# Indirect transfers issued one at a time, and layer 1's weighing in later units of its attention

## What was changed

Before, an indirect transfer was issued as soon as GpSimd was free, and all transfers of a stage counted up one semaphore (one for each batch and expert choice in the gathers). After, GpSimd waits before each transfer until the one before it has landed, in both scatters and both gathers. The lists `SCATTERS` and `GATHERS` say how many may be under way, one in each stage; each list of signals so has one entry. In layer 1's attention the weighing (`dve_combine`), the gate and the closing multiplication move to later units of VectorE, one group of them ahead of unit 15, and the tanh to later steps of ScalarE. The output rows of the chunks 1 and 2 are now copied out of PSUM as those of chunk 0 were, and multiplied later.

```diff
+SCATTERS, GATHERS = (1, 1), (1, 1)
...
-    scattered = [dma(f"scattered{L}") for L in range(2)]
+    scattered = [[dma(f"scattered{L}_{i}") for i in range(SCATTERS[L])] for L in range(2)]
...
-    picked = [dma(f"picked{i}") for i in range(6)]
+    picked = [[dma(f"picked{i}_{n}") for n in range(GATHERS[i >= 2])] for i in range(6)]
...
             for t in range(NT):
-                scattered[L].by(gpsimd.indirect_dma_start(
+                n, i = divmod(k * NT + t, len(scattered[L]))
+                signal = scattered[L][i]
+                if n > 0:
+                    gpsimd.wait_ge(signal.sem, signal.at(n))
+                signal.by(gpsimd.indirect_dma_start(
...
-    def pool_gather(L, k, b, target, signal):
+    def pool_gather(L, k, b, target, signals):
         for t in range(b * TPB, (b + 1) * TPB):
-            signal.by(gpsimd.indirect_dma_start(
+            n, i = divmod(t - b * TPB, len(signals))
+            if n > 0:
+                gpsimd.wait_ge(signals[i].sem, signals[i].at(n))
+            signals[i].by(gpsimd.indirect_dma_start(
...
-            act_heads(A, range(B), {14: [lambda: gate(0)], 16: [lambda: gate(1)], 24: [lambda: gate(2)], 27: [lambda: gate(3)]})
+            act_heads(A, range(B), {22: [lambda: gate(0)], 24: [lambda: gate(1)], 37: [lambda: gate(2)], 39: [lambda: gate(3)]})
...
-    def dve_heads(A, batches, beside):
+    def dve_heads(A, batches, beside, ahead={}):
...
+            for step in ahead.get(u, ()):
+                step()
             bank = take()
             vector.wait_ge(pv_done.sem, pv_done.at(done))
...
-        if A.general or c == 0:
+        if A.general or c <= 2:
...
-        vector.wait_ge(heads_read.sem, heads_read.at(5 * NC if A.general else 6))
+        vector.wait_ge(heads_read.sem, heads_read.at(5 * NC if A.general else 6 + 5 * c))
...
-                4: [lambda: dve_combine(0)], 5: [lambda: dve_combine(1)], 6: [lambda: dve_gate1(0)],
-                7: [lambda: dve_gate1(1), lambda: dve_finish_copied(A, 0)], 8: [lambda: dve_combine(2)],
-                9: [lambda: dve_combine(3)], 10: [lambda: dve_gate1(2)], 11: [lambda: dve_gate1(3)]})
+                7: [lambda: dve_combine(0)], 8: [lambda: dve_combine(1)], 9: [lambda: dve_gate1(0)],
+                10: [lambda: dve_gate1(1), lambda: dve_finish_copied(A, 0), lambda: dve_finish_copied(A, 1)],
+                13: [lambda: dve_combine(2)], 14: [lambda: dve_combine(3), lambda: dve_gate1(2)]},
+                {15: [lambda: dve_finish_copied(A, 2), lambda: dve_gate1(3)]})
```

More of the change, by code:

```diff
@@ L296, in build @@
              projected]
-    every += x_in + [router_in, qkv_in] + weights_in + experts_in + zeroed + scattered + rows_in + y_stored + picked
+    every += x_in + [router_in, qkv_in] + weights_in + experts_in + zeroed + rows_in + y_stored + sum(scattered + picked, [])
     N_WEIGHTS = [4, 15]
@@ L387, in pool @@
         gpsimd.wait_ge(xnT_made.sem, xnT_made.at(NC))
-        gpsimd.wait_ge(scattered[0].sem, scattered[0].at(NT))
+        for signal in scattered[0]:
+            gpsimd.wait_ge(signal.sem, signal.at(NT // len(scattered[0])))
         for i in range(2):
@@ L405, in pool @@
             gpsimd.wait_ge(pads_made.sem, t)
-        gpsimd.wait_ge(scattered[1].sem, scattered[1].at(2 * NT))
+        for signal in scattered[1]:
+            gpsimd.wait_ge(signal.sem, signal.at(2 * NT // len(scattered[1])))
         for i in range(2):
@@ L465, in load_rows @@
                 rows[:, g % 2, 0:m, :], routed_x[L][b0 * P:(b0 + m) * P, :].rearrange("(k p) d -> p k d", p=P)))
-        sync.wait_ge(scattered[L].sem, scattered[L].at(NT * (L + 1)))
+        for signal in scattered[L]:
+            sync.wait_ge(signal.sem, signal.at(NT * (L + 1) // len(scattered[L])))
         load_rows(0)
@@ L1031, in act_tanh0 @@
     def act_tanh0(c):
-        scalar.wait_ge(picked[c // 2].sem, picked[c // 2].at(TPB))
+        for signal in picked[c // 2]:
+            scalar.wait_ge(signal.sem, signal.at(TPB // GATHERS[0]))
         tanh_made.by(scalar.activation(ffn[:, part(c), :], xn[:, part(c), :], ACT.Tanh, scale=0.5))
@@ L1531, in dve_combine @@
         for k, (source, weight) in enumerate(((picked1, weight1), (xn, weight2))):
-            vector.wait_ge(picked[2 + 2 * (c // 2) + k].sem, picked[2 + 2 * (c // 2) + k].at(TPB))
+            for signal in picked[2 + 2 * (c // 2) + k]:
+                vector.wait_ge(signal.sem, signal.at(TPB // GATHERS[1]))
             if last is not None:
```

## The program it belongs to

```python
x = L0_attn_x
xn = _layernorm(x)
s = attention0(xn)                     # one head, causal, relu
g = _silu(ffn0(xn))                    # y[expert_idx, row]: the top expert of 8
x = x + s * g
xn = _layernorm(x)
s = attention1(xn)                     # 16 heads of 8
g = _silu(ffn1(xn))                    # out = sum of weight * y over the top 2 of 8, + 0.1 * shared
x = x + s * g
```

## Where the time went without the edit

| what | us |
|---|---|
| time, median of 3 runs (433.05 to 434.94) | 434.24 |
| profiled execution, its own time | 433.97 |
| span of that execution in the trace | 432.6 |
| TensorE busy | 371.4 (86%) |
| VectorE busy | 230.0 (53%) |
| ScalarE busy | 227.5 (53%) |
| GpSimd busy | 98.8 (23%) |
| load of a group of routed rows, median from issue to landing | 3.1 |
| layer 1's last gather starts at | 365.73 |
| transpose of the last unit of heads starts at | 423.19 |

### Profiler output for the unedited kernel

The page is one execution under the profiler, slowest core; times in us unless marked ns, Lnnn a source line. Parts: engine busy times, 40 slices in busy tenths (PEclk is TensorE's granted clock), DMA queues, the critical chain, the costliest instruction groups (busy, mean ns, idle before and its releaser), DMA issues.

```text
span 432.6 us, 8305 instructions
## 1 busy us (share of the span) xinstructions
PE 371.4 (86%) x2685; PEld 247.0 (57%) x2685; DVE 230.0 (53%) x583; ACT 227.5 (53%) x479; POOL 98.8 (23%) x123
## 2 busy tenths in 40 slices
PE   1979859999795899789996899999987999999982
PEld 0747749999574453345665899999971122222211
DVE  5586435643567928587687344443431235694613
ACT  2345525555456467512110355555548888888780
POOL 5027400000373001777400000000006777000000
PEclk9998999999999699999999899999999999999996
DMA  7999501111691200111200012212101212010001
GB/s 217 298 255 255 150 24 50 52 44 51 201 278 27 98 2 3 52 50 55 86 2 0 26 52 74 76 49 66 53 27 55 55 52 54 2 48 2 27 1 30
DMA packets 40650, 32.39 MB, mean 75 GB/s; under 512 B 4246, under 2 KB 34584, under 8 KB 40602
## 3 DMA queue, kind: packets, MB, share of 16 engines
q1 hardware_dynamic: 36378, 25.23, 20.4%
q0 software_dynamic: 3072, 6.30, 4.8%
q10 hardware_dynamic: 1152, 0.27, 0.3%
HBM read 19.46 MB, written 12.32 MB: 73 GB/s over the span
## 4 chain that ended last, share of the span: by engine, by line
PE 70%; ACT 12%; DVE 11%; issue 4%; DMA 1%; ACTq 1%; DVEq 0%
PE psum L553 15%; PE psum L562 13%; PE psum L796 10%; ACT share L1090 9%; PE psum L588 4%; DVE found L1481 4%; PE psum L726 3%; PE psum L606 3%; PE psum L744 2%; PE psum L735 2%; PE psum L667 2%; PE psum L597 2%; PE psum L821 2%; PE psum L518 2%; PE psum L541 2%
## 5 line engine op out<-in xcount | busy, mean ns | idle before, releaser
L1000 ACT ACTIVATE hidden<-psum,b 128x128 f32<-128x128 f32 x248 | 70.9, 369 | 77.3 <-PE psum L553 77.3
L1090 ACT ACTIVATE share<-psum 128x1024 f32<-128x1024 f32 x80 | 77.5, 1021 | 16.6 <-PE psum L796 16.5
L553 PE MATMUL psum<-rowsT,w_block 128*128 128x128 f32 x496 | 69.2, 284 | 4.5 <-DVE w_block L1369 3.2
L562 PE MATMUL psum<-w_all,hidden 128*128 x496 | 67.4, 279 | 1.9 <-ACT hidden L1000 1.2
L553 PEld LDWEIGHTS psum<-rowsT,w_block 128*128 128x128 f32 x496 | 61.2, 195 | 10.0 <-issue 4.4
L341 POOL DMA_INDIRECT routed_x<-xn,slots x48 | 46.9, 977 | 73.5 <-DVE slots L1289 59.5
L562 PEld LDWEIGHTS psum<-w_all,hidden 128*128 128x128 f32 x496 | 60.6, 192 | 2.5 <-issue 2.5
L796 PE MATMUL psum<-qp,kp 32*128 32x512 f32 x320 | 45.6, 639 | 10.2 <-ACT share L1090 8.7
L347 POOL DMA_INDIRECT xn<-routed_y,slots x32 | 31.1, 973 | 74.0 <-DMA routed_y<-y_rows 64.6
L1481 DVE TENSOR_REDUCE found<-psum 128x8 f32<-128x1024 f32 x32 | 37.7, 1219 | 11.4 <-PE psum L726 10.4
L821 PE MATMUL psum<-share,va 128*32 128x512 f32 x320 | 42.6, 605 | 1.1 <-ACT share L1090 1.1
(11 more groups left out here) (171 smaller groups left out, 458.1 us busy)
## 6 DMA issues: line engine op xcount, KB each, us to landing
w_all<-L_W SPq DMA_DIRECT2D x2, 2048.0 KB, 11.6
routed_x<-zeros SPq DMA_DIRECT2D x14, 256.0 KB, 5.0
rows<-routed_x SPq DMA_DIRECT2D x14, 256.0 KB, 3.1
routed_y<-y_rows SPq DMA_DIRECT2D x14, 256.0 KB, 2.4
x<-L_attn_x SPq DMA_DIRECT2D x4, 256.0 KB, 4.1
y<-x SPq DMA_DIRECT2D x4, 256.0 KB, 2.4
routed_x<-xn,slots POOLq DMA_INDIRECT x48, 2.2
kp<-L_b SPq DMA_DIRECT2D x1, 512.0 KB, 7.4
```

Source lines behind the costliest of these rows:

```text
L553: last = tensor.matmul(banks[2 + b % 2][:, j * P:(j + 1) * P], w1_block[:, b % 2, j * P:(j + 1) * P], rowsT[:, g % 2, k * P:(k + 1) * P], ...
L562: last = tensor.matmul(banks[4 + b % 4][:, 0:D], hidden[:, b % 3, j, :], w2_all[:, bass.ds(value[b], 1), j, :].rearrange("p o d -> p (o d) ...
L1000: last = scalar.activation(hidden[:, b % 3, j, :], banks[2 + b % 2][:, j * P:(j + 1) * P], func, bias=b1[:, L, bass.ds(e, 1), j:j + 1].rea ...
L1090: p_made.by(scalar.activation(exps[:, n % N_EXPS, 2 * half:2 * half + 2, :].rearrange("p r k -> p (r k)"), pairs[k % 3], ACT.Exp))
```

## A guess before measuring

It took TensorE's chain and GpSimd's queue of indirect transfers, mostly hidden behind it, as the bounds. 434 + 11 (layer 0's scatter) + 22 (its gather) + 13 (layer 1's scatter) + 5 (layer 1's end) = 485 us, between 471 and 504.

## Measured

New time over old: 1.1674, so slower.

The changed kernel takes 509.08 us (median of 10 runs, 504.66 to 513.01) against 435.04 us for the kernel before in the same comparison. The ratio is 1.1674, 95% interval [1.1626, 1.1721]: slower by 74 us. The ratio goes by the means of the fast runs, so it leaves out the one run of 513.01 us, which counts as slow. The profiled execution took 505.52 us and spans 504.1 us in the trace, near the low end of the runs.

The account below looks back on a forecast made before the run.

Parts of the forecast that it names:

- The other way that had been named: All stages: a lone transfer lands at GpSimd's 0.97 us end, cadence near 1.3 us, time 434 us; within 0.5%: chance 0.02.
- three stages pay: Layer 0's scatter +11 us, layer 0's gather +20 and +2 for loads beside it, layer 1's scatter +13.
- layer 1's gather stays nearly hidden: Layer 1's gather: ends some 45 us later, near 413 us on the old axis; weighing moved to unit 13 almost hides it.
- the moved work adds about 5 us at the end: Layer 1's attention: gate and multiplications just before and after the last units, whose transpose starts at 423.2 us: +5 us.
- +11, +22 and +13 us: Delays forecast at layer 0's first expert transpose, layer 0's gather with loads beside it, and layer 1's first expert transpose.
- the spacing was estimated at 2.4 us for scatters and 2.7 us for gathers: All four stages: cadence once each transfer waits for the one before to land, in place of 1.27 us.
- the median time to landing: Indirect transfers: landing taken as 2.2 us after the start for scatters, 2.6 us for gathers.
- 2 us had been allowed for the loads of the experts' weights: Layer 0's gather: loads of layer 1's experts run beside the first gathers and may slow them, +2 us.
- only the exposed part of a stage counts: Layer 1's scatter: last start 211.0 to 246.0 us, but rows in at 251.3 against a transpose at 238.2: only +13.
- the sum: Whole kernel: 434 + 11 + 22 + 13 + 5 = 485 us.

## Afterwards

### Why the prediction was right in kind and wrong in size

The main cause of the 74 us, shown: GpSimd's wait for each landing puts the whole latency of an indirect transfer between two starts. With the waits alone taken out of the changed kernel it took 439.5 us, so they cost 70 of the 74 us; with two transfers allowed under way it took 446.4 us, so the cost is the exposed landing and not the wait instruction. The other way that had been named (a lone transfer lands as GpSimd's 0.97 us end, and the time stays) fell: a lone scatter landed 2.23 us after its start.

- That the change would be clearly slower, and in which stages, held. It was forecast that three stages pay (layer 0's scatter and gather, layer 1's scatter), that layer 1's gather stays nearly hidden, and that the moved work adds about 5 us at the end. The traces show 67 of 71.5 us in these three stages and 5.3 us from the first gather of layer 1 to the end; the moved work without the waits costs 4 us (ratio 1.0087 [1.0049, 1.0124]).
- The steps that failed are the three sizes: +11, +22 and +13 us were forecast for layer 0's scatter, layer 0's gather and layer 1's scatter, and +18.5, +29.0 and +19.7 came. First, the spacing was estimated at 2.4 us for scatters and 2.7 us for gathers; it was 2.50 (2.23 to the landing and 0.27 to the next start) and about 2.78. Behind the landing the estimate had allowed 0.2 and 0.1 us to the next start. Over 15 and 31 steps of the scatters that is 1.5 and 3.1 us, over 14 steps of the gather 1.1; the gather's 15th step has no wait before it and took 1.26 us, 1.4 less than forecast.
- Second, and larger, the median time to landing was used for all transfers of a stage. In layer 0's scatter five of the first eight steps took 2.93 to 5.21 us, 6.2 us more in sum than at 2.5. In layer 0's gather the first two took 6.30 and 6.87 us, 7.6 us more than at 2.78, where 2 us had been allowed for the loads of the experts' weights; the other slow steps add 1.5 us. In layer 1's scatter three steps took 4.40, 2.98 and 3.86 us, 3.7 us more.
- The trace of the kernel before already held the largest of these. The 2.6 us used for the gathers is a median over two stages: the sixteen transfers of layer 0's gather alone took 2.5 to 6.8 us to land, median 5.4, while the queue, which did not wait, started one every 1.26 us and so hid it.
- The runs show the reason for it: with layer 1's expert weights loaded only after layer 0's gather the first gaps fell to 2.78 us, and the kernel took 497.0 us in place of 509.1. For layer 0's scatter the writes of zeros explain a part: without them beside it the third step took 2.50 us, against 3.5 to 5.2 in four traces with them, while the time, 506.1 us, does not differ beyond the intervals.
- Of the three slow steps of layer 1's scatter, where 8% of the DMA engines' time was used (250 to 273 us), that of 2.98 us is no slow transfer: it landed after 2.24 us, and 0.74 us passed before the next start in place of 0.27, where the code has one more wait, for the slots of the second expert choice. In the other two steps one packet of the DMA queue that the profile calls "q8 instruction" was moved, which holds for every other step over 2.6 us of this scatter in the four traces that issue it one at a time; but four steps of 2.50 to 2.51 us have one as well, and whether it is the cause was not tried.
- That only the exposed part of a stage counts held as forecast. Layer 1's scatter became 41.8 us longer (first to last start) and moved the next stage by 19.7; with that scatter alone free again the kernel took 488.7 us, 20 us less.
- Two small terms were not in the sum. The stretch from the tanh to layer 1's scatter became 2.8 us shorter; TensorE worked 27.5 us in it in place of 29.3 and VectorE 19.5 in place of 23.3, so some work seems to have been done before it, which no run isolates. The two expert stages became 1.9 us longer in sum, with a granted clock of 0.95 in place of 1.00 in layer 0's and 0.97 in place of 0.98 in layer 1's.

On the landing time the page "DMA: Bandwidth & Descriptors" of the Trainium skill, section "Anatomy of one DMA — SWDGE (gpsimd) path", gives a fit of 2.0 us plus the bytes at 436 GB/s; by that a transfer of 64 KB would take an estimated 2.15 us. The scatters' undisturbed 2.23 us are close to it, and the 2.5 us of undisturbed gathers lie above; the 6.0 us in which the first gather landed beside the weights' loads it does not cover.

### What to carry to other kernels

A queue of small indirect transfers issued one at a time pays its landing time on every step; the price is steps times (landing + restart - old spacing), less the slack of the stage that waits for the whole. Size it with the landing times of the very stretch, not with a median over several (here 5.4 us in the one gather against 2.6 for all), since a serial queue takes over every slow transfer in full: look at what plain loads run beside it. Here two under way brought back 63 of 70 us, with 2.23 to 2.5 us to a landing and a start every 1.27 us when free; beside the weights' load they did not suffice (gaps of 4.89 and 5.62 us). Work that reads the last transfers should be placed after their end: with this work at its old places the kernel took 537.0 us in place of 509.1, in a single run.

### What the runs showed of the hardware

An indirect gather of 64 KB beside a load of 4 MB took 6.3 to 6.9 us to the next start, against 2.78 us without it; yet when transfers were issued freely beside the same load, they still started every 1.26 us, and the tanh behind them ran at 136.77 us without waiting for a DMA. These, too, took long to land, 5.4 us in the median. Over all gathers of the trace of before, where the longest landing is one of these, the view reads:

```profile
DMA to landing us min/median/max: 2.4/2.6/6.8
```

The load so lengthened each transfer's latency far more than it slowed a free queue.

TensorE's granted clock fell after its long waits. The windows of the changed kernel (us; busy times of TensorE's matmuls and weight loads, VectorE, ScalarE and GpSimd; granted clock, DMA share, GB/s) around layer 0's first routed rows:

```profile
59.00:78.00 19.00, 0.42 (x3) 0.26 (x3) 0.76 (x4) 0.00 (x0) 5.79 (x6) 0.62 0.16 51
78.00:83.00 5.00, 3.26 (x14) 2.89 (x15) 1.55 (x4) 0.01 (x1) 0.00 (x0) 0.50 0.19 57
83.00:86.00 3.00, 3.00 (x23) 2.89 (x22) 0.80 (x3) 2.28 (x8) 0.00 (x0) 0.83 0.00 0
86.00:100.00 14.00, 13.98 (x120) 13.50 (x120) 7.77 (x20) 7.93 (x28) 0.00 (x0) 1.00 0.15 39
```

After 19 us with 0.42 us of matmuls it starts at 0.50, the level of 1.2 GHz, and is back at 1.00, 2.4 GHz, from 86 us; the four transposes take 1.10 us on the chain in place of 0.67. In the expert stages it costs little, even if all by which they grew is due to it: that of layer 0 is 1.33 us longer, that of layer 1 0.53 us.
